# A graph attention layer on eight cores: x loads and scores moved within each stage, and the last two tiles of a stage interleaved on TensorE

**Profiler page.** The page is one execution under the profiler, slowest core; times in us unless marked ns, Lnnn a source line. Parts: engine busy times, 40 slices in busy tenths (PEclk is TensorE's granted clock), DMA queues, the critical chain, the costliest instruction groups (busy, mean ns, idle before and its releaser), DMA issues.

```text
span 144.0 us, 2933 instructions; the slowest of 8 cores (141.3 to 144.0 us)
## 1 busy us (share of the span) xinstructions
PE 129.9 (90%) x1093; PEld 124.3 (86%) x1093; DVE 116.8 (81%) x304; ACT 43.0 (30%) x141; POOL 4.7 (3%) x13
## 2 busy tenths in 40 slices
PE   4749999999999998899999999999999999959930
PEld 3425999989999998899998999999999999959910
DVE  0578999689995995799968967999896799578983
ACT  3114940000259600000579000005592000335430
POOL 3001000000000000000000000000000000002121
PEclk9996899999999999999999999999999999999996
DMA  3999999999999999999999999999999998100111
GB/s 99 162 295 321 324 361 273 346 343 331 308 320 344 300 304 318 322 354 324 302 334 345 315 338 337 331 321 300 316 318 284 328 331 278 55 3 0 55 36 55
DMA packets 13773, 38.62 MB, mean 268 GB/s; under 512 B 1472, under 2 KB 4288, under 8 KB 13760
## 3 DMA queue, kind: packets, MB, share of 16 engines
q1 hardware_dynamic: 13760, 38.44, 83.5%
HBM read 37.91 MB, written 0.52 MB: 267 GB/s over the span
## 4 chain that ended last, share of the span: by engine, by line
DMA 61%; SPq 14%; DVE 11%; issue 5%; PE 4%; ACT 2%; DVEq 0%; ACTq 0%
DMA adj_sb<-adj_flat 61%; DVE wgt L639 7%; SPq L265 6%; SPq L258 5%; PE acc L314 3%; SPq L245 2%; DVE junk L587 1%; ACT work L513 1%; DVE work L708 1%; DVE stats L691 1%; DVE agg L683 1%; PE acc L391 0%; DVE work L718 0%; ACT agg L519 0%; PE p_one L391 0%
## 5 line engine op out<-in xcount | busy, mean ns | idle before, releaser
L314 PE MATMUL acc<-x_sb,wgt 128*128 128x129 f32 x896 | 103.1, 276 | 1.3 <-DVE wgt L639 1.3
L314 PEld LDWEIGHTS acc<-x_sb,wgt 128*128 128x128 f32 x896 | 101.3, 192 | 2.5 <-DVE wgt L639 1.9
L639 DVE SCALAR_TENSOR_TENSOR wgt<-p_one,g_cols,adj_sb 128x1024 f32<-128x1024 f32 (+2 forms) x44 | 42.2, 990 | 8.9 <-DMA adj_sb<-adj_flat 8.3
L639 DVE SCALAR_TENSOR_TENSOR wgt<-p_two,g_cols,adj_sb 128x1024 f32<-128x1024 f32 (+1 forms) x33 | 40.9, 1249 | 5.4 <-DMA adj_sb<-adj_flat 4.3
L491 ACT ACTIVATE x_sb<-x_sb,q_cols 128x128 f32<-128x128 f32 x56 | 17.2, 417 | 0.1
L587 DVE CUSTOM_DVE_ANT_0 junk<-x_sb,work 128x128 f32<-128x128 f32 x64 | 14.6, 288 | 2.4 <-DMA x_sb<-x_flat 2.3
L457 ACT ACTIVATE g_cols<-gap 128x16 f32<-128x16 f32 x4 | 0.9, 213 | 52.4 <-DVE gap L608 52.4
L314 PEld LDWEIGHTS acc<-own_scaled,wgt 128*128 128x128 f32 x128 | 14.7, 194 | 0.2 <-issue 0.2
L314 PE MATMUL acc<-own_scaled,wgt 128*128 128x129 f32 x128 | 14.6, 276 | 0.0
L302 PE MATMUL acc<-zeros 128*128 128x387 bf16 x23 | 6.1, 403 | 1.9 <-POOL zeros L811 1.9
L485 ACT ACTIVATE acc<-acc,shrink 128x129 f32<-128x129 f32 x24 | 6.5, 357 | 3.8 <-PE acc L314 3.8
(11 more groups left out here) (68 smaller groups left out, 50.6 us busy)
## 6 DMA issues: line engine op xcount, KB each, us to landing
adj_sb<-adj_flat SPq DMA_DIRECT2D x52, 512.0 KB, 19.4
adj_sb<-adj_flat SPq DMA_DIRECT2D x12, 320.0 KB, 16.6
x_sb<-x_flat SPq DMA_DIRECT2D x6, 516.0 KB, 19.5
adj_sb<-adj_flat SPq DMA_DIRECT2D x12, 192.0 KB, 12.2
x_sb<-x_flat SPq DMA_DIRECT2D x4, 258.0 KB, 5.4
out<-work SPq DMA_DIRECT2D x2, 128.0 KB, 1.9
out<-work SPq DMA_DIRECT2D x1, 192.0 KB, 2.2
aw_sb<-a_and_w SPq DMA_DIRECT2D x1, 65.0 KB, 2.0
```

The source lines that it names most:

```text
L314: return nc.tensor.matmul(acc_of(b), wgt[:, t % SLOTS, b * P:(b + 1) * P], table_of(t), start=False, stop=t == NT - 1, skip_group_check=True)
L639: return nc.vector.scalar_tensor_tensor(out=wgt[:, t % SLOTS, part], in0=(p_two, p_one)[s % 2][:, part], scalar=g_cols[:, t:t + 1], in1=ad ...
```

**Old kernel.**

| what | before |
| --- | --- |
| time, median of 2 runs | 145.38 us (145.28 to 145.47) |
| profiled execution: its time | 146.52 us |
| profiled execution: span of the slowest core | 144.0 us |
| spans of the eight cores | 141.3 to 144.0 us |
| TensorE busy (matmuls) | 129.9 us, 90% |
| VectorE busy | 116.8 us, 81% |
| ScalarE busy | 43.0 us, 30% |
| chain that ended last | DMA 61%, SyncE's queue 14%, VectorE 11%, TensorE 4% |
| DMA over the span | 38.62 MB, mean 268 GB/s |

**Computes.**

```python
Wh = h @ W_w.T                       # h = x: 8192 x 128, float32
e = (Wh @ a1)[:, None] + (Wh @ a2)[None, :]
e = where(e >= 0, e, 0.2 * e)
alpha = softmax(where(adj == 0, -1e9, e), axis=1)   # adj: 8192 x 8192, int32
agg = alpha @ Wh
return layer_norm(h + elu(agg), gamma, beta)
```

**Modification.** In each stage the x of the next stage came in two loads of eight tiles; now it comes in one of eight and two of four (the first stage's own x is unchanged, four loads of four). The first load and its scores move two tiles later in the first and third stage and one in the second, some scores move with them, and the last load stands just ahead of the tile after which the maximum is taken. On TensorE, `leave_stage` handles the last two tiles of a stage together: blocks 0 to 4 of the last tile but one, blocks 0 to 2 of the last, then blocks 5 to 7 of the last but one and 3 to 7 of the last.

```diff
--- before.py
+++ after.py
@@ -37,8 +37,9 @@
 
 XB = 4
 FIRST_GROUPS = STAGES[0][1] // XB
-X_LOADS = [(t, XB) for t in range(0, 2 * OWN, XB)] + [(t, OWN) for t in range(2 * OWN, NT, OWN)]
-X_AT = {1: 4, 4: 5, 7: 6, 10: 7, 16: 8, 19: 9, 22: 10, 26: 11, 32: 12, 35: 13, 38: 14, 42: 15}
+X_LOADS = [(t, XB) for t in range(0, STAGES[0][1], XB)] + [
+    (t0 + d, n) for t0, _ in STAGES[1:] for d, n in ((0, 2 * XB), (2 * XB, XB), (3 * XB, XB))]
+X_AT = {3: 4, 5: 5, 7: 6, 10: 7, 17: 8, 19: 9, 22: 10, 26: 11, 34: 12, 36: 13, 38: 14, 42: 15}
 MAX_AT = {10: 1, 26: 2, 42: 3}
 
 
@@ -329,14 +330,16 @@
                                              wgb_sb[:, D + n:D + n + 1].broadcast_to([P, P]), ident[:, :])
                 mm.then_inc(rows_wide, 1)
 
-            def tile(t):
+            def await_tile(t):
                 if t > 0:
                     pe.wait_ge(e_ready, t + 1)
                     pe.wait_ge(scaled, t)
                 else:
                     pe.wait_ge(first_scaled, 1)
                     pe.wait_ge(q_joined, 1)
-                for b in range(OWN):
+
+            def blocks(t, b0, b1):
+                for b in range(b0, b1):
                     if t == 0 and b % (OWN // 2) == 0:
 
                         pe.wait_ge(half_ready, b // (OWN // 2) + 1)
@@ -346,7 +349,21 @@
                     mm = product(t, b)
                     if t + 1 == STAGES[stage_of(t)][1] and b + 1 == PARTS[part_of(b)][1] < OWN:
                         mm.then_inc(part_used, 1)
-                mm.then_inc(used, 1)
+                if b1 == OWN:
+                    mm.then_inc(used, 1)
+
+            def tile(t):
+                await_tile(t)
+                blocks(t, 0, OWN)
+
+            def leave_stage(t):
+
+                await_tile(t - 1)
+                blocks(t - 1, 0, PARTS[1][1])
+                await_tile(t)
+                blocks(t, 0, PARTS[0][1])
+                blocks(t - 1, PARTS[1][1], OWN)
+                blocks(t, PARTS[0][1], OWN)
 
             def end_block(b):
                 for t in range(NT - BY_BLOCK, NT):
@@ -411,7 +428,10 @@
             for t in range(NT - ENDS):
                 if t - 1 in MAX_AT:
                     column_max(MAX_AT[t - 1])
-                tile(t)
+                if t + 1 == STAGES[stage_of(t)][1]:
+                    leave_stage(t)
+                elif t + 2 != STAGES[stage_of(t)][1]:
+                    tile(t)
 
             pe.wait_ge(scaled, NT - 1)
             for t in range(NT - ENDS, NT - BY_BLOCK):
```

**Forecast.** The prediction took the transfers to bound the kernel, TensorE close behind. TensorE's estimated gain of 0.92 + 0.6 = 1.5 us would mostly become idle time, perhaps 0.3 us reaching the end: 145.1 us, 8 times in 10 between 143.9 and 146.0 us.

**Outcome.** The kernel needs nearly the same time, 0.49% more.

| what | before | after |
| --- | --- | --- |
| time, median | 145.28 us (28 runs) | 146.32 us (29 runs) |
| ratio after / before | | 1.0049 (95% interval 1.0029 to 1.0070) |
| spans of the eight cores, profiled execution | 141.3 to 144.0 us | 142.0 to 144.1 us |
| VectorE done with all weights, mean of eight cores | 126.28 us | 126.92 us |
| from there to the end, mean of eight cores | 16.16 us | 16.11 us |

The kernel became 0.5% slower, 0.0049 x 145.28 = 0.7 us. The median of 146.32 us includes four slow runs; the ratio leaves them out, and by it the time after is 146.0 us. The fourth row is the start of the first `den` instruction on each core; the sixth is the share of queue q1 times the span. These come from one execution of each kernel, which took 146.52 us before and 146.07 us after, so their differences (0.64 us and 0.4 us) do not prove the ratio by themselves.

A forecast was written before the change was run, and what follows sets the result against it.

The forecast's parts named there:

- the transfers bound the kernel and TensorE stands close behind: Around the last stage end: DMA share 0.98 and 1.00, the end hanging on the last adjacency piece, TensorE close behind.
- what TensorE gains does not reach the end: Before the second projection: nearly all of TensorE's 1.5 us gain becomes idle time, where 1.55 us stand already.
- 0.92 us from the later loads: At 58 us: some adjacency tiles land before an x load, which may remove TensorE's 0.92 us wait for weights.
- 0.6 us from the interleaved order: At stage ends: accumulator blocks go earlier to the rescaling, saving some 0.2 us, or 0.6 us if all three are alike.
- The change moves no bytes off the queue: On the transfer queue: no bytes are removed; only some adjacency tiles land before an x load instead of behind it.
- the 0.3 us that the sum let through as a gain: At the kernel's end: perhaps 0.3 us of TensorE's gain arrives, on cores whose last transfers come early.
- the way to a slower kernel: Three stage ends: late weights stall TensorE 1.6 us each, 4.8 us, partly absorbed: 148.6 us; slower by over 2%: chance 0.04.

**Why the prediction was wrong.**

**The main cause.** The change cuts three x loads of eight tiles into six of four. That sends the same bytes in 432 packets more (14,192 where there were 13,760), on a stream of transfers that leaves almost no gap from 8 to 120 us (DMA share 0.98 to 1.01 on the slowest core before). With only this cut made, at the old place and with everything else as before, the kernel took 1.0045 times the time of before (1.0018 to 1.0073); the whole change took 1.0049 times (1.0029 to 1.0070), 0.7 us. With the eight-tile loads put back into the changed kernel the ratio was 0.9999 (0.9976 to 1.0023). The traces of three runs on one chip agree: the packets took 119.8 us (mean of eight cores) with only the loads and scores changed, and 119.2 us in each of the two with the eight-tile loads (the interleaved order alone, and the changed kernel with those loads).

**That the transfers bound the kernel and TensorE stands close behind: right, and closer than it was told.** Before and after, the end keeps its distance of 16.1 to 16.2 us (mean of eight cores) to the moment when VectorE has made the last weights. That moment came at 126.92 us where it had come at 126.28 us, and on the slowest core the chain that ended last is 61% and then 63% transfers. But on four of the eight cores before, 33 to 37% of that chain is TensorE, and in the run with nothing but the loads cut the slowest core ended behind TensorE (53% of the chain), which had waited 1.78 us for weights at 58 us. So a delay of the stream reaches the end in two ways: by its last piece, or by a wait in mid-kernel that TensorE never makes up.

**That what TensorE gains does not reach the end: right, but the gain itself was overestimated.** The prediction put it at 1.5 us: 0.92 us from the later loads (the wait at 58 us) and 0.6 us from the interleaved order. With the interleaved order alone the ratio was 0.9997 (0.9978 to 1.0016). ScalarE's wait for TensorE at the three rescalings together fell from 4.16 to 2.58 us (mean of eight cores; 2.96 us with the order alone, 2.80 us with only the loads and scores changed). The wait at 58 us that the later loads were to remove did go: the waits for weights near 30, 58 and 88 us fell from 1.2 to 0.1 us. But new ones came at the stage ends, and all of TensorE's waits for weights fell only from 1.58 to 1.31 us. TensorE reached its first finished sums no earlier (123.53 us before, 123.76 us after).

**"The change moves no bytes off the queue": this is the step that failed.** The sentence is true and was taken to mean that the stream's length stays. The diff shows the smaller loads, the kernel was argued to hang on the stream, and still the sum had no term for the cut. That term is +0.7 us; the 0.3 us that the sum let through as a gain did not appear. The forecast moved the time the wrong way, and the median of 146.3 us lies above its upper bound of 146.0 us (the 146.0 us by the ratio lies on it). The term could have been bounded ahead: 432 packets in 13,760 are 3.1% more, so if a packet cost the same whatever its length, the stream of 120 us would grow by 3.8 us. The measured 0.7 us is what these packets cost with the bytes unchanged.

**That late scores would stall TensorE at three stage ends (the way to a slower kernel, 148.6 us): it happened, at a fifth of the size, and it is not what made the kernel slower.** The changed kernel has 0.9 us of waits for weights at the three stage ends (mean of eight cores, none before) where 4.8 us were feared. With the scores and loads at their later places, the interleaved order on, and the loads of eight tiles put back, these waits are 0.1 us and the ratio was 0.9999. With only the loads and scores changed they are absent, and the loss was there all the same (1.0039, 1.0019 to 1.0060).

**What in a smaller load costs.** With four runs of 1,032 bytes for each partition in place of one of 4,128, and not one load more, the kernel took 1.0271 times the time (1.0212 to 1.0331). With eighteen loads more whose rows stayed at 4,128 bytes, each spread over the partitions, it took 0.9997 (0.9966 to 1.0028). So it is the data packets, more and shorter, that cost, and neither the eighteen loads nor the 16 short packets that come with each of them show a price here. By an estimate from these ratios one more data packet on each of the 16 engines costs 19 to 29 ns: 2.8 us for 2,304 / 16 = 144 with four loads of two tiles, 3.9 us for the same 144 with the short rows in one load, 0.7 us for 384 / 16 = 24 with the change. By its interval the last figure lies between 17 and 42 ns, so it fits either of the others. Why the one load of short rows cost more than the four loads is open.

The Trainium skill, page "DMA: Bandwidth & Descriptors", section "Why small descriptors are slow (HBM only)", tells of a fixed overhead of about 3 cycles for a packet. With the 850 MHz that the page states for the fabric, this would by an estimate be 27 x 3.5 ns, about 0.1 us, for the change (432 / 16 = 27 packets on each engine). The direction agrees with the runs; the size does not, and the measured 0.7 us decides. What the rest is made of these runs do not tell.

**What to carry to other kernels.**

When the chain of waits runs through a stream of transfers that hardly pauses, count packets as well as bytes. Here rows of 4,128 bytes cut to 2,064 in three of the six later x loads cost 0.5%, and cut to 1,032 in all six 2 to 2.7%. If a transfer must come in parts, parts that take every fourth partition cost nothing here, where parts with fewer tiles did. Before an interleaving is built for a busy engine, check whether that engine or what feeds it sets the end; here TensorE waited for the stream's weights and the order was worth nothing that can be seen.

**What the runs showed of the hardware that was not expected.**

Which partitions a load covers matters more than into how many loads it is cut. Four loads of 32 neighbouring partitions cost 5.25% (the queue's rate fell to about 200 GB/s in mid-kernel); the same four loads, the same number of packets, on every fourth partition cost nothing (0.9997). The two kernels differ in nothing else, but with the partitions a load also takes other rows of x from memory (32 neighbouring ones, or every fourth). Whether the writing or the reading side makes the difference was not separated.

The Trainium skill, page "SBUF — State Buffer", section "Door 1: The DMA port swizzle", states that partitions 0 to 31 reach only 8 of the 16 ports through which transfers enter. The two runs agree with it, without proving it: the neighbouring partitions were slow and the spread ones were not.
